# The token list of a mixture-of-experts layer laid out with its choices innermost, and router logits computed inside the layer norm before it

## The edit

- The layer norm of the eleventh stage has a new last argument, `follow`. After turning tile j, PE makes the two logits products of tile j-1 in columns 256 to 319 of that tile's bank, and ACT copies the result to a new tile `k.logits` after the copy of the next turned tile. PE waits for the router weights ahead of the layer norm. The block `l3f_logits` is gone; its store of the tokens and its constants are now issued in `l3f_route`.
- The eight largest are found on the logits. Maximum, subtraction, sum, reciprocal and product are gone from DVE's list; one small instruction negates the largest logit, and ACT takes the exponential of each tile with it as bias. The later renormalisation waits for that.
- PE makes the counts over all tokens first, and DVE starts on them before the counts by tile are there.
- `in_block`, `in_slot` and the numbers are laid out with the eight choices innermost. PE reads one choice out of them, at every eighth element.
- `in_block` is scaled by the token number plus one, by ACT with a number for each row, and no longer by POOL. `from_slot` is gone. `token_ids` takes two instructions in place of one.

```diff
 def layernorm_in(..., turned_out=None,
+                 follow=None):
...
+            def follow_tile(j):
+                pe.wait_ge(turned_taken, w0 + j + 1)
+                for out, lhsT, rhs, start, stop in follow_products(j, k.bank(4 + j % 4)):
+                    last = nc.tensor.matmul(out, lhsT, rhs, start=start, stop=stop, skip_group_check=True)
+                last.then_inc(follow_done, 1)
+
+            if follow is not None:
+                pe.wait_ge(*follow_loaded)
             for i in range(TILES + 3):
...
+                    if j >= 4 and follow is not None:
+                        pe.wait_ge(follow_taken, j - 3)
                     for c in range(DC):
                         last = nc.tensor.transpose(...)
                     last.then_inc(rows_turned, 1)
+                    if j >= 1 and follow is not None:
+                        follow_tile(j - 1)
+            if follow is not None:
+                follow_tile(TILES - 1)
...
         def _(act):
+            def take_follow(j):
+                act.wait_ge(follow_done, j + 1)
+                follow_out(j, k.bank(4 + j % 4)).then_inc(follow_taken, 1)
+
             for i in range(TILES):
                 act.wait_ge(rows_turned, t0 + i + 1)
                 turned_out(i, k.bank(4 + i % 4)).then_inc(turned_taken, 1)
+                if i >= 1 and follow is not None:
+                    take_follow(i - 1)
+            if follow is not None:
+                take_follow(TILES - 1)
...
-        layernorm_in(k, "l3x_out", down)
+        def logits(j, bank):
+            return [(bank[:, D:D + 64], k.XT[:, c, j * P:(j + 1) * P], router[:, c, :], c == 0, c == DC - 1)
+                    for c in range(DC)]
+
+        def logits_out(j, bank):
+            return nc.scalar.activation(k.logits[:, j, :], bank[:, D:D + 64], ACT.Copy)
+        layernorm_in(k, "l3x_out", down, follow=(k.next_loaded, logits, logits_out))
...
-        one_hot = lambda digit, i: (digit[:, i, :].unsqueeze(2).broadcast_to([P, chosen, P]),
-                                    numbers16[:, :].unsqueeze(1).broadcast_to([P, chosen, P]))
+        one_hot = lambda digit, i: (digit[:, i, :].unsqueeze(1).broadcast_to([P, P, chosen]), numbers16[:, :, :])
...
-                step(nc.vector.tensor_reduce(mx[:, :], p[:, :, :], AX.X, ALU.max))
-                nc.vector.tensor_tensor(p[:, :, :], p[:, :, :], spread(mx[:, :]), ALU.subtract).then_inc(max_ready, 1)
-                dve.wait_ge(exp_ready, 1)
-                step(nc.vector.tensor_reduce(total[:, :], p[:, :, :], AX.X, ALU.add))
-                step(nc.vector.reciprocal(total[:, :], total[:, :]))
-                step(nc.vector.tensor_tensor(p[:, :, :], p[:, :, :], spread(total[:, :]), ALU.mult))
                 for i in range(TILES):
-                    last = nc.vector.max(top[:, i, :], p[:, i, :])
+                    last = nc.vector.max(top[:, i, :], k.logits[:, i, :])
                 step(last)
+                nc.vector.tensor_scalar(mx[:, :], top[:, :, 0], -1.0, None, ALU.mult).then_inc(max_ready, 1)
...
-                dve.wait_ge(ranked, 1)
+                dve.wait_ge(counted, 1)
                 step(nc.vector.tensor_scalar(n_blocks[:, :], k.bank(1)[:, :experts], 1.0 / P, 0.5 - 0.5 / P,
                                              ALU.mult, ALU.add))
...
                 step(nc.vector.tensor_tensor(base[:, :], ends[:, :], n_blocks[:, :], ALU.subtract))
+                dve.wait_ge(ranked, 1)
...
-                nc.vector.scalar_tensor_tensor(from_slot[:, :, :], slot16[:, :, :], -1.0,
-                                               token.unsqueeze(2).broadcast_to([P, TILES, chosen]),
-                                               ALU.mult, ALU.add).then_inc(digits_ready, 1)
+                dve.wait_ge(numbers_ready, 1)
...
-                nc.vector.tensor_scalar(token_ids[:, :], k.bank(2)[:, :P], token[:, 0:1], None, ALU.add)
+                step(nc.vector.tensor_scalar(unused_token[:, :], k.bank(2)[:, :P], 0.0, token1[:, 0:1],
+                                             ALU.is_equal, ALU.mult))
+                nc.vector.scalar_tensor_tensor(token_ids[:, :], k.bank(2)[:, :P], -1.0, unused_token[:, :],
+                                               ALU.add, ALU.add)
...
                 act.wait_ge(max_ready, 1)
-                nc.scalar.activation(p[:, :, :], p[:, :, :], ACT.Exp).then_inc(exp_ready, 1)
+                for i in range(TILES):
+                    nc.scalar.activation(p[:, i, :], k.logits[:, i, :], ACT.Exp, bias=mx[:, i:i + 1]).then_inc(exp_ready, 1)
+                act.wait_ge(numbers_ready, 1)
+                for i in range(TILES):
+                    act.wait_ge(by_block, i + 1)
+                    nc.scalar.activation(in_block[:, i, :, :], in_block[:, i, :, :], ACT.Copy,
+                                         scale=token1[:, i:i + 1]).then_inc(scaled_ready, 1)
...
-                pool.wait_ge(digits_ready, 2)
-                for i in range(TILES):
-                    pool.wait_ge(by_block, i + 1)
-                    nc.gpsimd.tensor_tensor(in_block[:, i, :, :], in_block[:, i, :, :],
-                                            from_slot[:, i, :].unsqueeze(2).broadcast_to([P, chosen, P]),
-                                            ALU.mult).then_inc(scaled_ready, 1)
+                nc.gpsimd.memset(ones_bf[:, :], 1.0)
+                nc.gpsimd.tensor_copy(earlier_bf[:, :], earlier).then_inc(ones_ready, 1)
+                nc.gpsimd.tensor_copy(numbers16[:, :, :], numbers.unsqueeze(2).broadcast_to([P, P, chosen]))
+                nc.gpsimd.tensor_scalar(token1[:, :], token, 1.0, None, ALU.add).then_inc(numbers_ready, 1)
...
-                        last = nc.tensor.matmul(k.bank(2)[:, :P], in_slot[:, i, n, :], in_block[:, i, n, :],
+                        last = nc.tensor.matmul(k.bank(2)[:, :P], in_slot[:, i, :, n], in_block[:, i, :, n],
...
                 def normalise():
+                    dve.wait_ge(exp_ready, TILES)
```

More of the change, by code:

```diff
@@ L336, in half_of, with layernorm_in @@
     return m, slice(half * HALF, (half + 1) * HALF)
-def layernorm_in(k, label, products, extras=(), times=1.0, out_scale=None, rows=None, eps=1e-5, turned_out=None):
+def layernorm_in(k, label, products, extras=(), times=1.0, out_scale=None, rows=None, eps=1e-5, turned_out=None,
+                 follow=None):
     nc = k.nc
@@ L2363, in l3_ffn @@
         block16, slot16 = sb("block16", [P, TILES, chosen], F16), sb("slot16", [P, TILES, chosen], F16)
-        numbers16, from_slot = sb("numbers16", [P, P], F16), sb("from_slot", [P, TILES, chosen], F16)
+        numbers16, token1 = sb("numbers16", [P, P, chosen], F16), sb("token1", [P, TILES])
+        unused_token = sb("unused_token", [P, P])
         unused = sb("unused", [P, 1])
-        in_block = sb("in_block", [P, TILES, chosen, P], F16)
-        in_slot = sb("in_slot", [P, TILES, chosen, P], F16)
+        in_block = sb("in_block", [P, TILES, P, chosen], F16)
+        in_slot = sb("in_slot", [P, TILES, P, chosen], F16)
         expert, experts_row = sb("expert", [P, 1]), sb("experts_row", [1, P], I32)
@@ L2378, in l3_ffn @@
         rows_stored = k.sem("l3f_rows_stored")
[L2380 to L2389, removed]
         names = ("max", "exp", "kept", "ranked", "expert", "expert_turned", "block_ready", "slot_ready", "by_block",
-                 "scaled", "listed")
+                 "scaled", "listed", "ones_ready", "numbers_ready", "counted")
         (max_ready, exp_ready, kept_ready, ranked, expert_ready, expert_turned, digits_ready, slot_ready, by_block,
-         scaled_ready, listed) = (k.sem("l3f_" + n) for n in names)
+         scaled_ready, listed, ones_ready, numbers_ready, counted) = (k.sem("l3f_" + n) for n in names)
+        lowest = -3.0e38
         spread = lambda t: t.unsqueeze(2).broadcast_to([P, TILES, experts])
-        one_hot = lambda digit, i: (digit[:, i, :].unsqueeze(2).broadcast_to([P, chosen, P]),
-                                    numbers16[:, :].unsqueeze(1).broadcast_to([P, chosen, P]))
+        one_hot = lambda digit, i: (digit[:, i, :].unsqueeze(1).broadcast_to([P, P, chosen]), numbers16[:, :, :])
         with nc.Block("l3f_route") as block_:
@@ L2459, in _ @@
                 act.wait_ge(max_ready, 1)
-                nc.scalar.activation(p[:, :, :], p[:, :, :], ACT.Exp).then_inc(exp_ready, 1)
+                for i in range(TILES):
[5 more added lines that the diff above has]
+                                         scale=token1[:, i:i + 1]).then_inc(scaled_ready, 1)
             @block_.gpsimd
             def _(pool):
-                pool.wait_ge(digits_ready, 2)
-                for i in range(TILES):
-                    pool.wait_ge(by_block, i + 1)
-                    nc.gpsimd.tensor_tensor(in_block[:, i, :, :], in_block[:, i, :, :],
-                                            from_slot[:, i, :].unsqueeze(2).broadcast_to([P, chosen, P]),
```

(19 more changed lines are left out.)

12 lines of the change are left out of this document (9 added, 3 removed).

## The program it belongs to

```python
x = _layernorm(x + _L3_xattn_ref(x, ids, ctx, ctx, ctx))
x = _layernorm(x + _L3_ffn_ref(x, gate_weight, w_gate, w_up, w_down))

def _L3_ffn_ref(hidden_states, gate_weight, w_gate, w_up, w_down):   # E, K, I = 64, 8, 96
    logits = x @ gate_weight.T
    scores = softmax(logits, axis=-1)
    topk_w, topk_idx = top_k(scores, K)
    topk_w = topk_w / sum(topk_w)
    # the 8192 (token, choice) pairs, sorted by expert
    g, u = ragged_dot(sorted_tokens, w_gate, sizes), ragged_dot(sorted_tokens, w_up, sizes)
    out  = ragged_dot(silu(g) * u, w_down, sizes)
    # put back in the tokens' order, weighed by topk_w and summed over the K choices
```

## Baseline

| | |
|---|---|
| median of the runs | 1993.46 us (1992.19 to 1999.12) |
| the profiled execution: time, span of its instructions | 2002.99 us, 2001.2 us |
| busy in the span: PE, DVE, ACT, POOL | 1519.1, 1192.4, 829.3, 575.2 us |
| last layer norm of the eleventh stage, first product to last turned tile | 1577.2 to 1609.6 us |
| logits block, first product to last copy | 1610.3 to 1617.65 us |
| routing block, first instruction to `token_ids` | 1617.98 to 1666.83 us |
| experts, combination | 1667 to about 1930, to 2001.2 us |

### One profiled run, no edit

The page is one execution under the profiler, slowest core; times in us unless marked ns, Lnnn a source line. Parts: engine busy times, 40 slices in busy tenths (PEclk is TensorE's granted clock), DMA queues, the critical chain, the costliest instruction groups (busy, mean ns, idle before and its releaser), DMA issues. The chain is left out here.

```text
span 2001.2 us, 26001 instructions
## 1 busy us (share of the span) xinstructions
PE 1519.1 (76%) x8419; PEld 924.1 (46%) x8419; DVE 1192.4 (60%) x2274; ACT 829.3 (41%) x1630; POOL 575.2 (29%) x585
## 2 busy tenths in 40 slices
PE   6899779985267477777899987998997945999900
PEld 4656435554143122245344444335564634888800
DVE  3537642246745799987999984543365464444343
ACT  3237421213624665634999972210463101333300
POOL 0100200212020699944000001112102426555375
PEclk9999889997689699998555558998798956999955
DMA  2100000011000000001343330000000005999932
GB/s 83 58 10 2 2 21 1 24 55 48 1 29 0 0 1 0 0 1 76 59 74 73 72 64 32 0 0 1 1 2 15 1 21 172 336 342 342 313 102 87
DMA packets 117813, 126.19 MB, mean 63 GB/s; under 512 B 75088, under 2 KB 93648, under 8 KB 116272
## 3 DMA queue, kind: packets, MB, share of 16 engines
q1 hardware_dynamic: 108512, 99.48, 16.3%
q0 software_dynamic: 9168, 25.05, 3.9%
HBM read 88.97 MB, written 18.74 MB: 54 GB/s over the span
## 5 line engine op out<-in xcount | busy, mean ns | idle before, releaser
L1639 POOL TENSOR_TENSOR l_drive<-l_area,l_xpad 128x512 f32<-128x512 f32 x128 | 158.4, 1270 | 88.6 <-ACT l_xpad L1657 88.6
L436 POOL TENSOR_TENSOR rstd<-var,minus_half 128x1 f32<-128x1 f32 x96 | 61.1, 637 | 368.2 <-DVE var L407 368.2
L1613 PE MATMUL psum<-l_drive,consts 128*128 128x512 f32 x256 | 136.2, 635 | 37.7 <-DVE l_drive L1704 37.7
L2032 ACT ACTIVATE l2x_rings<-psum,l2x_mx,l2x_q_s 128x1024 f32<-128x1024 f32 x128 | 154.3, 1205 | 8.6 <-DVE l2x_mx L2003 6.5
L1989 DVE TENSOR_REDUCE l2x_mx<-psum 128x1 f32<-128x1024 f32 x128 | 155.6, 1217 | 0.9 <-PE psum L1955 0.9
L1698 DVE TENSOR_TENSOR_SCAN l_state<-psum,l_drive 128x512 f32<-128x512 f32 x128 | 152.5, 1212 | 5.1 <-ACT psum L1670 4.5
L2510 POOL DMA_INDIRECT l3f_rows<-moe_rows,l3f_token_ids x127 | 120.6, 949 | 97.8 <-PE psum L2537 90.2
L1955 PE MATMUL psum<-l2x_kT,l2x_qT 48*128 48x512 bf16 x256 | 130.0, 612 | 14.1 <-ACT l2x_rings L2032 5.8
L355 ACT ACTIVATE XT<-psum 128x256 f32<-128x256 f32 x88 | 33.9, 385 | 242.5 <-PE psum L376 242.5
L2548 PE MATMUL psum<-l3f_xT,l3f_of_expert 128*96 128x128 f32 x1016 | 134.0, 276 | 0.0
L2595 DVE COPY l3f_xT<-psum 128x256 f32<-128x256 f32 x127 | 53.9, 424 | 133.0 <-PE psum L2537 123.4
(11 more groups left out here) (477 smaller groups left out, 3340.2 us busy)
## 6 DMA issues: line engine op xcount, KB each, us to landing
l3f_of_expert<-in_experts SPq DMA_DIRECT2D x127, 320.0 KB
moe_out<-l3f_y_out SPq DMA_DIRECT2D x127, 128.0 KB
arena<-in_pack SPq DMA_DIRECT2D x1, 3660.0 KB, 12.1
arena<-in_pack SPq DMA_DIRECT2D x1, 3277.0 KB, 10.7
arena<-in_pack SPq DMA_DIRECT2D x1, 2688.0 KB, 9.8
arena<-in_pack SPq DMA_DIRECT2D x1, 2303.0 KB, 8.7
l3f_rows<-moe_rows,l3f_token_ids POOLq DMA_INDIRECT x127
arena<-in_pack SPq DMA_DIRECT2D x1, 1538.0 KB, 6.7
```

The source lines that it names most:

```text
L1613: nc.tensor.matmul(sum_bank(c), k.identity[:, :], drive[:, (4 * i + c) % 8, :], start=n == 0, stop=n == states - 1, skip_group_check=True) ...
L1639: nc.gpsimd.tensor_tensor(drive[:, (4 * i + c) % 8, :], dx[:, c, half * HALF:(half + 1) * HALF], b_copy[:, i % 2, :], ALU.mult).then_inc(d ...
L2032: nc.scalar.activation(e[:, i % 3, :], score_banks(i).rearrange("p b t -> p (b t)"), ACT.Exp, bias=mx[:, i % 4, 1:2], scale=q_s[:, i:i + 1 ...
```

## Forecast, written ahead of the run

The routing chain from the last turned tile to `token_ids` was taken to delay the whole kernel; 9.9 us before the list plus 15.5 in it less 0.4 gave 25.0, so 1993.5 became 1968.5 us, range 1958 to 1982.

## Timing with the edit

New time over old: 0.9896, so faster.

The changed kernel takes 1970.21 us (median of four runs, 1968.33 to 1982.32) against 1994.53 for the kernel before: ratio 0.9896, interval 0.9853 to 0.9938. Timed again beside other kernels it took 1966.72 us, ratio 0.9875 (0.9852 to 0.9897). The forecast was 1968.5, and a gain of 25.0 us where 24.3 came. Executions at a lower clock than the others (one of the changed kernel, 2007.90 us) are left out of the ratios. The first interval alone leaves room for a gain between 12 and 29 us.

What follows compares the result with a forecast made beforehand.

Steps and rivals of the forecast that it cites:

- logits within the layer norm: Eleventh stage: the separate logits block's 8.34 us shrinks to 2.8 us inside the layer norm, gaining 5.5 us.
- softmax off the chain, less the negation: Start of routing: 3.8 us of softmax leaves DVE's chain, the negation adds 0.15, gain 3.6 us.
- GpSimd's constants in the way of DVE: Routing: POOL making 1024 numbers may meet DVE, costing nothing to 1.5 us, taken as 0.3.
- counts first, `from_slot` gone: Routing after `kept`: places start at 2.6 us instead of 3.7, gaining 1.0, plus 0.1 for `from_slot`.
- the list: Routing's comparisons, scaling and products: 33.9 us becomes 18.4 with PE slowest, gain 15.5 us.
- The comparisons: DVE in the list: 0.6 us a step with 16-bit neighbours innermost, between bounds of 0.6 and 1.13.
- The strided reads: PE in the list: eight products reading every eighth element take 2.0 us, between bounds 1.01 and 3.5.
- my case: Whole kernel: PE's strided reads set the list's pace, gain 25.0 us to 1968.5 us; chance 0.45.
- the rival of unchanged comparisons: List: comparisons stay at 1.13 us, list gains 12.8, 22 in all, giving 1971 us; chance 0.13.
- The case of free reads: List: PE's strided reads cost nothing, list gains 21.2, 30.7 in all, giving 1963 us; chance 0.25.
- Given back later: Experts start earlier, but DMA and weight loads swallow most of it; under 10 us left, 1987 us; chance 0.06.
- a lower clock in the experts: Experts' granted clock falls from 0.94 to 0.80, PE's work grows 36 us, result about 2004 us; chance 0.04.

## Review

### Why the prediction was right, point by point

Terms in us by the forecast, and between the same instructions of the two traces or by the kernel that undoes the part:

| step | forecast | measured |
|---|---|---|
| logits within the layer norm | 5.5 | 5.3 |
| softmax off the chain, less the negation | 3.6 | 3.6 in the traces, 4.2 undone |
| GpSimd's constants in the way of DVE | -0.3 | -0.1 (38.84 us to the end of `kept`, 38.74 where GpSimd makes fewer numbers), within the row above |
| counts first, `from_slot` gone | 1.1 | 1.1 |
| subtotal: first comparison earlier, counted from the layer norm's first product | 9.9 | 10.05 |
| the list | 15.5 | 15.9 |
| `token_ids` | -0.4 | -0.3 |
| sum of the last three | 25.0 | 25.6 |

*The logits.* The layer norm's period grew to 4.12 us, as written (4.1). What was right in the method was to take the pace of the logits products at half clock (0.88 us a tile) and halve it for a stretch at full clock: the period grew by 0.45 us. Three such groups stand ahead of the last tile's product, and the layer norm, first product to last turned tile, took 1.3 us longer (33.76 against 32.43), as forecast.

*The softmax.* Gone from the chain without a substitute. By the traces, the time from the first instruction of routing to the end of `kept` fell by 3.79 less 0.17.

*The counts.* As written: PE's counts by tile set the start of the places, 2.76 us after `kept` against the 2.6 forecast. DVE waits 0.96 us for them, so up to that more gain there needs fewer or smaller products, not a quicker DVE.

*The comparisons.* 0.68 us each and 0.60 from start to start, against the 0.6 taken from the copy of that size. The row of a copy with one source stood in for an operation with two, and it fitted. The rule of the Trainium skill cited beside it (VectorE: DVE Perf Modes, the perf-mode tier table: the double rate for a two-tensor operation in 16 bit) agrees with the 0.677 us of the trace and with 1.21 for the layout with the digit repeated innermost.

*The strided reads.* This was the weakest step: twice the lower bound, between 1.0 and 3.5 us, with no row of that form. That the cost is there was argued; that it came out at a factor of two was a guess that hit, and so in part luck. Measured are 2.03 for one group by itself and 1.90 in a row. Had I taken the nearest row, the sum would have been 30.7. The experiments show the cause as far as I argued it, and put nearly all of it in the moving operand. The rule of the Trainium skill (SBUF — State Buffer, the note on cachelines: full rate needs two accesses in a line of 16 bytes) agrees with the rise between 8 bytes (1.10 us) and 16 (2.03); for the stationary operand these runs show next to no penalty, which the rule doesn't tell apart.

*ACT.* 1.15 us by itself, against 1.05. It cost nothing: it stays under DVE's 1.2 a pair, as forecast, and PE was slower still. With two choices innermost the pace is DVE's.

*Rivals.* The times alone would not have told my case from the rival of unchanged comparisons: 1970.21 us lies between their 1968.5 and 1971, and nearer to the second. The rows do: comparisons of 0.67 us, products of 2.03. The case of free reads is what two choices innermost do (12.7 us for the list, as that rival had it); that of unchanged comparisons is what numbers innermost do (20.6, as worked out). Given back later, and a lower clock in the experts: neither came as written, the mean over 250 us is 0.94 as before. But both have a small part: the 2.7 us by which what follows `token_ids` grew go with the lower clock (0.67 against 0.84) 10 to 20 us into it, for which the sum had no term.

Ahead of the chain there is a difference that I had not considered: see the last section. It happens to be absent from the comparison of the two first profiles, as both had it.

### What to carry to other kernels

A layout is read by more than one engine: put just enough neighbours innermost for the writer's fast mode (here two 16-bit elements) and keep the steps of TensorE's moving operand at 8 bytes or less (as measured at half clock). An engine that takes turns with DVE costs more than its own time: before the change a tile took 3.97 us where GpSimd's product took 2.81. What a part of a change is worth depends on which others are made already: moving the scaling from GpSimd to ACT was worth 13.3 us in the old layout and 8.4 in the new one, the layout 2.5 without GpSimd and 7.5 with it. And when a gain is one per cent of a long kernel, measure it between two instructions that both kernels have: that stretch repeated within 0.02 us while the whole scattered by more than ten (1966 to 1982).

### What the runs showed of the hardware that I had not expected

**TensorE's two operands differ.** At half clock, eight f16 products of 128x128 took 1.01 us with the moving operand 2 or 4 bytes apart, 1.10 at 8 (both operands), 1.99 at 16; with the stationary operand alone at 16 bytes 1.05.

**GpSimd can be shut out for microseconds.** A scaling of 2.84 us took 9.24 while DVE ran comparisons back to back, and none of these was slowed.

**One unchanged stage has two lengths.** From the load issued at the start of the ninth stage to that at the start of the eleventh it took either 315.3 to 315.5 or 328.1 to 328.3 us: the first in six of the fourteen profiles, the second in eight, that of the kernel before and the first of the changed kernel among them. Most of the difference lies from the start of the tenth stage's attention on (123.6 against 111.8 us to the start of the eleventh stage). Windows in the first profile of the changed kernel, then in the second:

```profile
1420.00:1440.00 20.00, 17.91 (x104) 10.03 (x104) 7.88 (x17) 8.85 (x25) 0.00 (x0) 0.60 0.01 1
1440.00:1460.00 20.00, 20.00 (x187) 12.80 (x185) 11.48 (x24) 11.39 (x31) 0.00 (x0) 0.80 0.00 1
```

```profile
1420.00:1440.00 20.00, 19.60 (x194) 12.45 (x194) 12.34 (x26) 14.34 (x41) 0.00 (x0) 1.00 0.01 2
1440.00:1460.00 20.00, 20.00 (x218) 12.39 (x216) 13.89 (x29) 13.21 (x38) 0.00 (x0) 1.00 0.00 1
```

In the first the granted clock is 0.60 and then 0.80 while the attention runs; in the second it is 1.00 at once. What makes the difference stays open. At 12.6 us it is half of the gain of this change and larger than the 5.5 us between eight and two choices innermost, so a single time cannot rank those.
